# Causal mask added by TensorE in the score banks, row maxima in two VectorE reductions, exponentials read from PSUM

### Which function is being tuned?

```python
q = (x @ Wq.T + bq).reshape(B, N, H, D).transpose(0, 2, 1, 3)
k = (x @ Wk.T + bk).reshape(B, N, H, D).transpose(0, 2, 1, 3)
v = (x @ Wv.T + bv).reshape(B, N, H, D).transpose(0, 2, 1, 3)
scores = jnp.einsum('bhqd,bhkd->bhqk', q, k) * SCALE
mask = _window_mask(N, N)                 # here: allowed where key <= query
scores = jnp.where(mask[None, None], NEG_INF, scores)
attn = jax.nn.softmax(scores, axis=-1)
out = jnp.einsum('bhqk,bhkd->bhqd', attn, v)
out = out.transpose(0, 2, 1, 3).reshape(B, N, C)
return out @ Wo.T + bo
```

### What was edited?

TensorE puts the mask into both banks of a unit with one product each (the identity times the mask, 384 columns) and adds the scores to it; VectorE takes the row maxima of two heads in one reduction, two reductions a unit; ScalarE reads the exponentials' input from PSUM and writes SBUF. The scores of unit u + 2 now wait for the exponentials of unit u, where they waited for its maxima. In VectorE's order the maxima come ahead of the low parts of K and Q. Rounded copies of mask and identity are made once, by ScalarE.

```diff
+        mask_r = sb("mask_r", [P, 3 * P], f32r, where=a1)
+        ident_r = sb("ident_r", [P, P], f32r, where=a1)
...
                 if not (isinstance(g, int) and g * UN + u < 2):
-                    pe.wait_ge(s_ttr, g * UN + u - 1)
+                    pe.wait_ge(s_exp, g * UN + u - 1)
+                for r in (2 * pair, 2 * pair + 1):
+                    pe.matmul(ps[:, r, 0:3 * P], ident_r[:, :], mask_r[:, :], start=True, stop=False, skip_group_check=True)
                 for qt in range(TB):
                     keys = (qt + 1) * P
                     for part in range(2):
...
                                              k_parts[strip, part, b * N:b * N + keys],
-                                             start=part == 0, stop=part == 1, skip_group_check=True)
+                                             start=False, stop=part == 1, skip_group_check=True)
                 last.then_inc(s_s, 1)
...
+            pe.wait_ge(s_maskr, 2)
             for u in range(3):
                 scores(0, u)
...
                         o = QB[qt] + i * (qt + 1) * P
-                        w = p_sb[:, u % SR, o:o + (qt + 1) * P]
-                        last = act.activation(w, w, ACT.Exp, scale=SCALE,
+                        last = act.activation(p_sb[:, u % SR, o:o + (qt + 1) * P],
+                                              ps[:, 2 * (u % 2) + i, QK[qt]:QK[qt] + (qt + 1) * P], ACT.Exp, scale=SCALE,
                                               bias=nmax[:, u % SR, 2 * qt + i:2 * qt + i + 1])
...
+            act.wait_ge(s_const, 3)
+            act.activation(mask_r[:, :], mask[:, :], ACT.Copy).then_inc(s_maskr, 1)
+            act.activation(ident_r[:, :], ident[:, :], ACT.Copy).then_inc(s_maskr, 1)
             act.wait_ge(s_small, 16 * 5)
...
                 for qt in range(TB):
-                    w = (qt + 1) * P
-                    for i in range(2):
-                        j = 2 * qt + i
-                        last = dve.tensor_tensor_reduce(p_sb[:, u % SR, QB[qt] + i * w:QB[qt] + (i + 1) * w],
-                                                        ps[:, 2 * pair + i, QK[qt]:QK[qt] + w],
-                                                        mask[:, qt * P:qt * P + w], 1.0, FLOOR, ALU.add, ALU.max,
-                                                        rmax[:, u % SR, j:j + 1])
+                    last = dve.tensor_reduce(rmax[:, u % SR, 2 * qt:2 * qt + 2],
+                                             ps[:, 2 * pair:2 * pair + 2, QK[qt]:QK[qt] + (qt + 1) * P], AX.X, ALU.max)
                 last.then_inc(s_ttr, 1)
...
             def group(g, last=False):
                 for u in range(UN):
+                    over, ahead = divmod(u + 3, UN)
+                    if not (last and over):
+                        masked(g + over, ahead)
                     if not last:
                         if u - 1 in PROJ_K:
                             k_low(g + 1, PROJ_K[u - 1], PROJ_BANK)
                         if u - 1 in PROJ_Q:
                             q_strips(g + 1, PROJ_Q[u - 1], PROJ_BANK)
-                    over, ahead = divmod(u + 3, UN)
-                    if not (last and over):
-                        masked(g + over, ahead)
```

More of the change, by code:

```diff
@@ L40 @@
 STR = P // GH
-FLOOR = -3.0e38
 EXP_MAX = 87.0
@@ L152, in adaln_block_kernel @@
         k_parts = sb("k_parts", [P, 2, T], f32r, where=a1)
-        spare = sb("spare", [P, 2 * GH * T - (TB * XW - C) - (2 * 6 * P + C + 8)], where=a1)
+        spare = sb("spare", [P, 2 * GH * T - (TB * XW - C) - (2 * 6 * P + C + 8) - 4 * P - 32], where=a1)
         SR, TR = 4, 4
@@ L263, in adaln_block_kernel @@
         s_s = sem("s_s")
+        s_maskr = sem("s_maskr")
         s_ttr = sem("s_ttr")
```

### What does the profiler show before the change?

The page is one execution under the profiler, slowest core; times in us unless marked ns, Lnnn a source line. Parts: engine busy times, 40 slices in busy tenths (PEclk is TensorE's granted clock), DMA queues, the critical chain, the costliest instruction groups (busy, mean ns, idle before and its releaser), DMA issues.

```text
span 428.3 us, 8587 instructions
## 1 busy us (share of the span) xinstructions
PE 375.1 (88%) x2808; PEld 323.1 (75%) x2808; DVE 304.5 (71%) x865; ACT 236.0 (55%) x516; POOL 110.8 (26%) x124
## 2 busy tenths in 40 slices
PE   4597888998888679999989998999999999999950
PEld 4484655665566468788868888999999999999950
DVE  4958568757777697727794267788888888888830
ACT  1345468757678363355413346666666666666720
POOL 5321251000000002000026606143434343433332
PEclk9999789989899989999989999999999999999995
DMA  8410620560000196298216234442423232323262
GB/s 238 192 51 1 171 79 2 169 227 2 0 2 2 16 385 252 59 428 334 99 32 253 101 41 84 79 62 49 65 49 70 49 66 44 73 41 73 33 148 25
DMA packets 21993, 44.39 MB, mean 104 GB/s; under 512 B 5340, under 2 KB 17884, under 8 KB 20672
## 3 DMA queue, kind: packets, MB, share of 16 engines
q1 hardware_dynamic: 14720, 32.22, 21.8%
q0 software_dynamic: 6832, 11.33, 14.2%
q10 hardware_dynamic: 416, 0.53, 0.3%
HBM read 33.48 MB, written 11.63 MB: 105 GB/s over the span
## 4 chain that ended last, share of the span: by engine, by line
PE 63%; DVE 20%; issue 6%; ACT 6%; POOL 1%; DMA 1%; ACTq 1%; DVEq 0%; POOLq 0%
PE ps L630 54%; DVE p_sb L1293 4%; PE ps L799 3%; PE ps L813 2%; DVE w_lo L1608 2%; ACT w_hi L1190 2%; DVE p_t L1303 2%; DMA wmod_first<-in_wmod 1%; ACT q_sub L1049 1%; DVE act_lo L1554 1%; DVE act_f L1540 1%; PE ps L922 1%; PE ps L786 1%; POOL acc L556 1%; DVE w_lo L1532 1%
## 5 line engine op out<-in xcount | busy, mean ns | idle before, releaser
L1608 DVE TENSOR_TENSOR w_lo<-w_raw,w_hi 128x768 fp32r<-128x768 f32 x72 | 69.0, 958 | 10.8 <-ACT w_hi L1190 8.1
L556 POOL DMA_INDIRECT acc<-y_out,of_slot x23 | 36.7, 1595 | 92.9 <-DVE y_out L1621 90.5
L1190 ACT ACTIVATE w_hi<-w_raw 128x768 fp32r x72 | 60.3, 837 | 0.0
L1058 ACT ACTIVATE p_sb<-p_sb,nmax 128x256 f32<-128x256 f32 (+1 forms) x128 | 47.5, 443 | 6.4 <-DVE nmax L1299 6.2
L1188 ACT ACTIVATE r_f<-ps 128x256 f32<-128x256 f32 (+1 forms) x75 | 25.1, 334 | 46.9 <-PE ps L630 44.7
L630 PE MATMUL ps<-xt_hi,w_hi 128*128 128x256 f32 x160 | 47.6, 297 | 1.6 <-DVE xt_lo L1520 0.9
L630 PE MATMUL ps<-xt_hi,w_lo 128*128 128x256 f32 x160 | 45.2, 283 | 0.0
L630 PE MATMUL ps<-xt_lo,w_hi 128*128 128x256 f32 x160 | 45.2, 282 | 0.0
L799 PE MATMUL ps<-ident,p_sb 128*128 128x128 f32 x192 | 29.5, 294 | 14.3 <-DVE p_t L1303 12.2
L1293 DVE CUSTOM_DVE_ANT_0 p_sb<-ps,mask 128x256 f32<-128x256 f32 (+1 forms) x128 | 37.9, 352 | 2.2 <-PE ps L786 0.9
L630 PE MATMUL ps<-xt_lo_odd,w_hi 128*128 128x128 f32 x140 | 38.6, 275 | 0.0
(11 more groups left out here) (246 smaller groups left out, 1010.5 us busy)
## 6 DMA issues: line engine op xcount, KB each, us to landing
w_raw<-in_experts SPq DMA_DIRECT2D x8, 1920.0 KB, 11.8
w_raw<-in_shared SPq DMA_DIRECT2D x2, 1920.0 KB, 9.3
slots_x<-zeros SPq DMA_DIRECT2D x8, 260.0 KB, 3.1
xg<-slots_x SPq DMA_DIRECT2D x8, 256.0 KB, 2.9
x_all<-in_x SPq DMA_DIRECT2D x4, 256.0 KB, 4.4
wmod_rest<-in_wmod SPq DMA_DIRECT2D x1, 1024.0 KB, 8.0
acc<-x_all SPq DMA_DIRECT2D x4, 256.0 KB, 12.2
acc<-y_shared POOLq DMA_DIRECT2D x1, 1024.0 KB
```

The costliest lines, as they stand in the source:

```text
L556: pool.indirect_dma_start(acc[:, :], bass.IndirectOffsetOnAxis(ap=of_slot[:, block, AT_TOKEN - C:AT_TOKEN - C + 1].bitcast(i32), axis=0), ...
L1058: last = act.activation(w, w, ACT.Exp, scale=SCALE, bias=nmax[:, u % SR, 2 * qt + i:2 * qt + i + 1])
L1190: act.activation(w_hi[:, tile, :], next_weights(2, eid, tile), ACT.Copy).then_inc(s_wh, 1)
L1608: dve.tensor_tensor(w_lo[:, tile, :], next_weights(2, eid, tile), w_hi[:, tile, :].bitcast(fp32), ALU.subtract).then_inc(s_wlo, 1)
```

### What were the times without the change?

| | before |
|---|---|
| median of 3 runs | 430.34 us (428.8 to 433.65) |
| profiled execution, its own time | 430.11 us |
| its span | 428.3 us |
| granted TensorE clock, mean | 0.96 |
| TensorE busy | 375.1 us (88%) |
| VectorE busy | 304.5 us (71%) |
| ScalarE busy | 236.0 us (55%) |

### Did it help?

The edit cost 1.9% of the run time.

| | before | after |
|---|---|---|
| median of 4 runs | 432.0 us (428.8 to 435.49) | 439.13 us (438.19 to 439.84) |
| profiled execution, its own time | 430.11 us | 438.19 us |
| its span | 428.3 us | 436.0 us |
| granted TensorE clock, mean | 0.960 | 0.971 |

The ratio of after to before is 1.0189, 95% interval 1.0111 to 1.0267: slower by 7 us. Every ratio and interval in this text compares fast runs alone, while a median is that of all runs, so a ratio need not be the quotient of two medians.

The account below looks back on a forecast made before the run. Attention was taken as bound by a chain alternating between VectorE, TensorE and ScalarE, with no engine full. Three groups 5.1 us, last group 0.6 us back, start about 1 us: 5.5 us slower, some absorbed, 435.5 us, range 427 to 441.

Parts of the forecast that it names:

- the three groups with projections: Attention groups that also hold K and Q projections: 3 x (2.6 - 0.9) = 5.1 us slower.
- the start: Start of the attention stage: about 1 us slower, as the third unit's scores wait for the first exponentials.
- the last group: Last attention group, without projections: gives back 0.6 us.
- The gap between the projections: K projection's end to Q projection's start: 3.1 us in place of 1.8, 1.3 us more, twice in each of three groups.
- The saving on VectorE: VectorE's row maxima: two reductions, overlapped about 1.1 us against 1.22 us, saving 0.1 to 0.2 us a unit.
- The group's sum: One group with projections: 2.6 us more, less 0.9 us from shorter maxima in perhaps six of eight units.
- The later release of the banks: Scores' wait for exponentials: short outside the start, as the transposes behind the scores want the same exponentials; no size given.

### Why was the prediction right?

The forecast was 5.5 us slower, 435.5 us, by way of a longer gap between K and Q projection. Measured were 439.13 us: 7.1 us between the medians and 7.7 us between the profiled spans. Direction and mechanism held. By parts of the profiled executions, the three groups with projections were put at 5.1 us and took 5.15 us more, by errors that cancel; the start was put at 1 us and came 2.0 us later, 1.28 us of it by the change; the last group was to give back 0.6 us and gave back 0.04.

**The main cause.** The kernel became 7 us slower (439.13 against 432.0 us) because VectorE takes K's low part only behind the row maxima of a later unit. The scores of that unit are issued by TensorE behind the K projection, and the Q projection waits for K's low part. With that one operation put back ahead of the maxima and everything else of the change kept, the kernel took 432.07 us, ratio to before 0.9991 (0.9943 to 1.004); with the new order alone, in the kernel before, it took 439.06 us, ratio 1.0198 (1.0054 to 1.0341). From a K projection's start to the Q projection's start the kernel before took 21.96 us in six pairs and the kernel after 29.16 us, 7.20 us more.

That these 7.20 us come so near to the whole is partly chance. The attention stage grew by 7.11 us: the first K projection inside the groups starts 2.0 us later, the six gaps are 7.20 us longer, the five stretches from a Q projection's start to the next K projection's start are 2.73 us shorter together (49.18 in place of 51.91 us), and what follows the last Q projection's start is 0.64 us longer.

**The mask products beside it.** In the new order TensorE's mask products count as well: with them left out, and the mask with them, but the new order kept, the kernel took 431.63 us, ratio 0.9996 (0.9929 to 1.0063). With the new order and the mask still added by VectorE it took 439.06 us. So in this order the shorter maxima, the exponentials from PSUM and the later release save 7.4 us together, and the products take 7.5 us. With the low parts ahead of the maxima neither shows: the products alone gave 431.25 us, and the whole change but the order 431.65 us. The order is the main cause because it slows the kernel by itself and the products do not.

**The gap between the projections.** The prediction said 3.1 us in place of 1.8 from the K projection's end to the Q projection's start, as scores, mask products, maxima and low part follow each other. In the kernel after two of them measure 3.25 and 3.12 us. Over all six pairs, 1.3 us each had been forecast (7.8 us) and 1.2 us were measured; the first pair of the kernel before was itself long, 4.59 us. The two mask products of a unit had been put at 0.33 us, where the row that it names (0.72 us for 1,536 columns) gives 0.36 for 768; they took 0.35 us. This step was right.

**The saving on VectorE.** The prediction put the two reductions at 0.42 and 0.69 us, 1.1 us together, and the saving at 0.1 to 0.2 us a unit. They took 421 and 680 ns, 1.03 us together in the chain, against 1.22 us for the four operations and their accumulator reads. The reductions stream the same number of elements from PSUM as the operations that they replace, so what they save is, by these rows, the fixed part of two operations and the accumulator reads. The Trainium skill, in "VectorE: DVE Perf Modes", section "Why PSUM operands drop a tier", says that a PSUM operand in fp32 is held to the basic rate. The trace agrees: the second reduction has 256 elements more and takes 259 ns more, 1.0 ns an element, and the operations replaced had about the same slope (420 against 285 ns for 128 elements more).

**The group's sum was right by two errors that cancel, which was luck.** It gave each of the three groups with projections 1.7 us: 2.6 us for the two longer gaps, less 0.9 us for shorter maxima. The first K projections of successive groups start 29.68 and 29.41 us apart in the kernel after, where they were 28.79 and 27.48: 0.9 and 1.9 us more. The third group, up to the last group's first maxima, took 25.78 in place of 23.45 us: 2.3 us more. But the sum left out TensorE's mask products behind the Q projection and in the other steps, 0.35 us where TensorE comes from a projection and 0.55 us behind the values, six times in a group on the chain, of which the sum held only the two in front of the Q projections. It also left out what stood against them: the low spells of the clock. In the kernel before, transposes and values between 86.90 and 89.84 us ran at the lower of the clock's two levels (length, busy times, granted clock):

```profile
86.90:89.84 2.94, 2.94 (x23) 1.77 (x23) 1.67 (x10) 0.88 (x2) 0.00 (x0) 0.50 1.08 357
...
114.30:117.30 3.00, 2.95 (x23) 1.80 (x23) 1.74 (x10) 0.95 (x3) 0.00 (x0) 0.51 0.00 0
```

A granted clock of 0.50 is 1.2 of 2.4 GHz. The six transposes took 1.51 us and the values 1.44 us there, against 0.85 and 0.79 us at full clock, so 1.3 us are lost in such a spell. The kernel before has one in each of the three groups, at 59.17, 86.89 and 114.35 us. The lower level came after a stretch in which TensorE was busy for 3.19 of 4.40 us (82.50 to 86.90) while it waited for VectorE. In the kernel after there is none from 60 to 150 us. The Trainium skill, in "TensorE: Matmul & The Clock Gate", section "What's actually happening", puts it thus: "the default state is throttled, and activity releases the throttle". The trace agrees in that it shows only these two levels and the lower one behind idle time.

**The last group** was to give back 0.6 us, as it has no projections. From its first maxima to the last statistics it took 22.98 us before and 22.94 us after: nothing was given back. Three units' maxima lie on its chain, each 0.2 us shorter, and one pair of mask products, 0.55 us.

**The start** was to cost 1 us, as the third unit's scores would wait for the first exponentials. The first K projection inside the groups starts at 48.68 in place of 46.68 us, 2.0 us later. But 0.72 us of this are there before anything that the change touches, because the first weight transfer took 5.52 in place of 4.79 us. Counted from the last transposes ahead of the attention, which start at 17.90 and 17.18 us, the K projection comes after 30.78 in place of 29.50 us: the change costs 1.28 us, a little more than forecast. The wait stands one unit later than the prediction had it: the third unit's mask products start at 37.26 us without one, the fourth unit's wait 1.92 us for exponentials. The kernel before had waits of its own there (its transposes waited 2.7 us for a copy and 1.3 us for exponentials), and the five pairs of mask products on the new chain, 0.35 to 0.64 us each, had not been counted:

```profile
41.19 0.59 PE L784 MATMUL ps<-mask_r,ident_r 128*128 128x384 f32 x2 [1.92 <-ACT p_sb L1062]
```

**The later release of the banks** was called short elsewhere because the transposes want the same exponentials. In the kernel after that holds behind the start: the mask products waited 0.9 us for exponentials between 70 and 156 us. As a general statement it failed: made alone in the kernel before, the later release took 437.55 us, ratio 1.0161 (1.0086 to 1.0236), with a granted clock of 0.92 in place of 0.95 from 60 to 150 us.

**Where the rest of the change went.** With the low parts ahead of the maxima as before, the mask on TensorE, two reductions and exponentials from PSUM gave 431.65 us, ratio 1.0008 (0.996 to 1.0056); the interval leaves room for a gain or a loss of 2 us. VectorE's maxima are 0.2 us shorter a unit, but the chain of that kernel runs through TensorE alone around the projections, and TensorE got 0.35 us a unit more. The mask products alone cost nothing in the kernel before (431.25 us, ratio 0.9999), and the clock then stayed up: in the profiled executions its mean was 0.980 against 0.960.

### What carries over to other kernels?

An operation that another engine waits for should not be put behind one whose input is not issued yet, even where its queue is idle: the idle time then moves ahead of the early operation and does not get filled. Before reordering a queue, look up in the trace when the input of the operation that is to go first becomes ready; here it was the scores, issued behind the K projection and ready 1.1 us after its end, while in the kernel before the low part began 1.0 us after it: the two come due almost together, and then it counts who is waited for. And price work that moves from one engine to another on the engine that gets it, in the stretch where that engine will carry the chain: here the same products cost nothing in one order and 7.5 us in the other.

### What did the runs show of the hardware?

- Added TensorE work was free in the kernel before. Two products of 384 columns a unit take 0.35 us where they follow a projection; over 32 units an estimate from this figure is 11 us of matmuls. The kernel with them took 431.25 us against 433.72 us without on the same chip (ratio 0.9999), with a mean granted clock of 0.980 in place of 0.960.
- The products and the clock went together in all eight profiled kernels. From 60 to 150 us the granted clock was 1.00 in the four that have mask products and 0.90, 0.92, 0.94 and 0.95 in the four that have none.
- On one chip the time of one and the same kernel largely followed the granted clock. Executions of the kernel before with a mean of 0.964 took 428.05, 428.35, 428.88 and 429.98 us; with 0.960 they took 429.38 to 432.78 us, and with 0.949 to 0.953 432.7 us and more.
- A mask product behind the values' matmuls (32 columns of weights) takes 0.55 us for the pair in the chain, behind a projection 0.35 us. Behind another unit's scores, at 32.51 us, it is 0.55 us too. What makes the 0.2 us was not tested.
- The first weight transfer of a kernel, started at 1.34 us in each, took from 4.79 to 7.71 us in the profiled executions, and the last transposes ahead of the attention started later by as much.
- ScalarE's exponentials took 365 and 487 ns (128 and 256 elements) from PSUM, and 392 and 495 ns from SBUF.
